# A sigmoid rewritten as one plus a hyperbolic tangent, with the row exponentials spread over the slots, in a fused attention and soft mixture kernel

## The diff under test

The sigmoid becomes a hyperbolic tangent of half the argument; sigmoid(a) is (1 + tanh(a / 2)) / 2. The half goes into the scale of `gate_q`. The one becomes a column: the sum of the gated values over the 512 keys of a batch, for every head dimension. GpSimd adds the four chunks of gated values with three 128x256 additions a batch (`add_values`), TensorE sums over the partitions with two one-column matmuls (`sum_values`), VectorE copies the result out of PSUM with a factor of two (`copy_value_sum`), and the product with `gate_q` subtracts that column first (the sign is in the factor of minus a half). Each row exponential moves to a slot of its own, after that slot's last activation of scores; the two column exponentials stay in slot j = 2. The residual input `xr` has two buffers where it had four, its load comes one slot later, and so does the addition of `bo`, which is now in the slot just before the one in which VectorE reads it.

```diff
@@ buffers and load (SP)
-        xr = sb("xr", [P, 4, D])
+        xr = sb("xr", [P, 2, D])
+        value_acc = sb("value_acc", [P, KC, P])
...
+        value_sum_ps = f0[:, D + H:D + H + 2]
...
-                    c = s - 2
+                    c = s - 3
                     if chunk_ok(c):
-                        if c >= 4:
-                            sp.wait_ge(y_step, per_slot(i, 3 * (c - 4) + 1, 3))
-                        sp.dma_start(xr[:, c % 4, :], x_rows[bass.ds(per_slot(i, c * P, P), P), :])\
-                            .then_inc(xr_loaded[c % 4], 16)
+                        if c >= 2:
+                            sp.wait_ge(y_step, per_slot(i, 3 * (c - 2) + 1, 3))
+                        sp.dma_start(xr[:, c % 2, :], x_rows[bass.ds(per_slot(i, c * P, P), P), :])\
+                            .then_inc(xr_loaded[c % 2], 16)
@@ GpSimd
+                def add_values(i, c):
+
+                    b, j = c // TC, c % TC
+                    split = lambda k: vpad[:, b % 2, k, :, :].rearrange("p a (o d) -> p a o d", d=HD)[:, :, 0:3:2, :]
+                    total = value_acc[:, :, :].rearrange("p k (a o d) -> p (k a) o d", o=2, d=HD)
+                    pool.wait_ge(v_gated, per_slot(i, c + 1))
+                    if j == 1 and b >= 1:
+                        pool.wait_ge(value_sum_ready, per_batch(i, b))
+                    if j > 1:
+                        pool.wait_ge(value_acc_step, per_batch(i, 3 * b + j - 1, 3))
+                    nc.gpsimd.tensor_tensor(total, split(0) if j == 1 else total, split(j), ALU.add).then_inc(value_acc_step, 1)
...
-                    c = s - 3
+                    c = s - 4
...
-                        pool.wait_ge(xr_loaded[c % 4], per_batch(i, 16 * (c // 4 + 1), 16))
-                        nc.gpsimd.tensor_tensor(xr[:, c % 4, :], xr[:, c % 4, :], bo_all[:], ALU.add)\
+                        pool.wait_ge(xr_loaded[c % 2], times(i, 16 * (c // 2 + 1), 16 * LOOP_SLOTS // 2))
+                        nc.gpsimd.tensor_tensor(xr[:, c % 2, :], xr[:, c % 2, :], bo_all[:], ALU.add)\
                             .then_inc(xb_ready, 1)
... (xrn, unchanged)
+                    if chunk_ok(s + 3) and s % TC != 1:
+                        add_values(i, s + 3)
@@ ScalarE
-                        nc.scalar.activation(res[:, u, 2 * t:2 * t + 2, :], score_ps[t][:, :, :], ACT.Sigmoid,
-                                             bias=-THRESH * SHARP, scale=SHARP).then_inc(sig_done, 1)
+                        nc.scalar.activation(res[:, u, 2 * t:2 * t + 2, :], score_ps[t][:, :, :], ACT.Tanh,
+                                             bias=-THRESH * SHARP / 2, scale=SHARP / 2).then_inc(sig_done, 1)
...
+                def row_softmax(i, c):
+                    b, t = c // TC, c % TC
+                    act.wait_ge(log_step, per_slot(i, c + 1))
+                    if b >= 2 and t == 0:
+                        act.wait_ge(crec_ready, per_batch(i, b - 1))
+                    nc.scalar.activation(logit[:, b % 2, t, :], logit[:, b % 2, t, :], ACT.Exp, scale=-1.0,
+                                         bias=rmin[:, b % 2, t:t + 1], accum_out=csum[:, b % 2, t:t + 1]).then_inc(row_exp, 1)
+
+                def column_softmax(i, b):
+                    act.wait_ge(soft_max, per_batch(i, b + 1))
+                    for k in range(KC):
+                        nc.scalar.activation(logitT[:, b % 2, k, :], logitT[:, b % 2, k, :], ACT.Exp, scale=-1.0,
+                                             bias=cmin[:, k:k + 1], accum_out=esum[:, b % 2, k:k + 1]).then_inc(col_exp, 1)
...
+                    if attn and chunk_ok(s - 7):
+                        row_softmax(i, s - 7)
                     b = s // TC - 2
-                    if batch_ok(b) and j == 2:
-                        ... (4 row and 2 column exponentials in one burst)
+                    if batch_ok(b) and j == 2 and attn:
+                        column_softmax(i, b)
@@ TensorE
+                    if c >= 9 and c % TC == 1:
+                        pe.wait_ge(value_sum_copied, per_batch(i, c // TC - 1))   # in project_v
...
+                def sum_values(i, b):
+
+                    pe.wait_ge(value_acc_step, per_batch(i, 3 * (b + 1), 3))
+                    pe.wait_ge(v_shifted, per_slot(i, min(TC * b + 8, NCH)))
+                    for half in range(KC):
+                        last = nc.tensor.matmul(value_sum_ps[:, half:half + 1], value_acc[:, half, :], minus_half[:, 0:1],
+                                                start=True, stop=True)
+                    last.then_inc(value_sum_ready, 1)
...
+                    if attn and j == 1:
+                        sum_values(i, b)
                     if chunk_ok(s + 7):
                         project_v(i, s + 7)
@@ VectorE
-                    nc.vector.tensor_tensor(coll[:, b % 2, half, :], coll_ps[:, :], gate_q[:, half, :], ALU.mult)\
+                    dve.wait_ge(value_sum_copied, per_batch(i, b + 1))
+                    nc.vector.scalar_tensor_tensor(out=coll[:, b % 2, half, :], in0=coll_ps[:, :], scalar=value_sum[:, half:half + 1],
+                                                   in1=gate_q[:, half, :], op0=ALU.subtract, op1=ALU.mult)\
                         .then_inc(coll_done, 1)
+
+                def copy_value_sum(i, b):
+
+                    dve.wait_ge(value_sum_ready, per_batch(i, b + 1))
+                    if b >= 1:
+                        dve.wait_ge(coll_done, per_batch(i, 2 * b, 2))
+                    nc.vector.tensor_scalar(value_sum[:], value_sum_ps, 2.0, None, ALU.mult).then_inc(value_sum_copied, 1)
```

More of the change, by code:

```diff
@@ L136, in seq_block_kernel @@
         mu_whole = res[:, 2, 1, :].rearrange("p (k n) -> p k n", k=KC)
+        value_sum = sb("value_sum", [P, 2])
         gate_q = sb("gate_q", [P, 2, T])
         coll = sb("coll", [P, 2, 2, T])
-        xr = sb("xr", [P, 4, D])
+        xr = sb("xr", [P, 2, D])
+        value_acc = sb("value_acc", [P, KC, P])
         y = sb("y", [P, 2, D])
@@ L198, in seq_block_kernel @@
         x_loaded = [sem(f"x_loaded{k}") for k in range(4)]
-        xr_loaded = [sem(f"xr_loaded{k}") for k in range(4)]
+        xr_loaded = [sem(f"xr_loaded{k}") for k in range(2)]
         x1_stored = [sem(f"x1_stored{k}") for k in range(2)]
@@ L218, in seq_block_kernel @@
         logT_ready, logT_copied = sem("logT_ready"), sem("logT_copied")
-        soft_max, soft_exp, esum_ready, crec_ready = sem("soft_max"), sem("soft_exp"), sem("esum_ready"), sem("crec_ready")
+        soft_max, esum_ready, crec_ready = sem("soft_max"), sem("esum_ready"), sem("crec_ready")
+        row_exp, col_exp = sem("row_exp"), sem("col_exp")
+        value_sum_ready, value_sum_copied = sem("value_sum_ready"), sem("value_sum_copied")
+        value_acc_step = sem("value_acc_step")
         disp_turned = sem("disp_turned")
@@ L718, in slot @@
                             act.wait_ge(coll_done, per_batch(i, 2 * (b - 1) + half + 1, 2))
-                        nc.scalar.activation(gate_q[:, half, :], f1[:, :], ACT.Copy, scale=1.0 / (GATE_SCALE * W_SCALE * W_SCALE))\
+                        nc.scalar.activation(gate_q[:, half, :], f1[:, :], ACT.Copy, scale=0.5 / (GATE_SCALE * W_SCALE * W_SCALE))\
                             .then_inc(gate_copied, 1)
@@ L747, in slot @@
                             hidden_gelu(0, a)
+                    if not attn and chunk_ok(s - 7):
+                        row_softmax(i, s - 7)
+                    if not attn and batch_ok(b) and j == 2:
+                        column_softmax(i, b)
                 def hidden_gelu(g, a):
@@ L1046, in hidden_layer @@
                             pe.wait_ge(v_shifted, NCH)
+                            pe.wait_ge(value_sum_copied, B)
                         else:
@@ L1300, in residual @@
                         dve.wait_ge(xb_ready, per_slot(i, c + 1))
-                        nc.vector.tensor_tensor(y[:, c % 2, :], wo_bank(c), xr[:, c % 4, :], ALU.add).then_inc(y_step, 1)
+                        nc.vector.tensor_tensor(y[:, c % 2, :], wo_bank(c), xr[:, c % 2, :], ALU.add).then_inc(y_step, 1)
                     if step == 1:
@@ L1361, in split_combine @@
                 def split_combine(i, b):
-                    dve.wait_ge(soft_exp, per_batch(i, 6 * b + TC, 6))
+                    dve.wait_ge(row_exp, per_batch(i, TC * (b + 1), TC))
                     if b >= 1:
@@ L1374, in column_max @@
                     if b >= 1:
-                        dve.wait_ge(soft_exp, per_batch(i, 6 * b, 6))
+                        dve.wait_ge(col_exp, per_batch(i, KC * b, KC))
                     nc.vector.tensor_reduce(cmin[:], logitT[:, b % 2, :, :], AX_X, ALU.min).then_inc(soft_max, 1)
                 def normalise_dispatch(i, b):
-                    dve.wait_ge(soft_exp, per_batch(i, 6 * (b + 1), 6))
+                    dve.wait_ge(col_exp, per_batch(i, KC * (b + 1), KC))
+                    dve.wait_ge(row_exp, per_batch(i, TC * (b + 1), TC))
```

(2 more changed lines are left out.)

## What the kernel has to compute

```python
x_norm = layernorm(x) * ln_w + ln_b                      # x: (16, 512, 256), 16 heads of 16
q, k = l2norm(heads(x_norm @ Wq)), l2norm(heads(x_norm @ Wk));  v = heads(x @ Wv)
align = einsum('bhtd,bhsd->bhts', q, k)
resonance = sigmoid((align - THRESH) * SHARP)            # no softmax over s
modulation = resonance * gate_q[..., :, None] * gate_k[..., None, :]
collapse = einsum('bhts,bhsd->bhtd', modulation, v)
x1 = layernorm(x + collapse @ Wo + bo)
logits = einsum('bnd,des->bnes', l2norm(layernorm(x1)), l2norm(mu))
dispatch = softmax(logits, axis=1)                       # over the 512 tokens: column exponentials
combine = softmax(logits.reshape(B, N, E * S), axis=-1)  # over the 256 slots: row exponentials
slot_in = einsum('bnd,bnes->besd', xn, dispatch)         # then a gelu expert per e, combined back
out = layernorm(x1 + ffn(slot_in, combine))
```

## Where the time went without the edit

| quantity | before |
| --- | --- |
| time, median of 3 (lowest to highest) | 1041.84 us (1038.3 to 1042.39) |
| the profiled execution's own time | 1038.26 us |
| its span in the trace | 1036.5 us |
| busy: PE, DVE, ACT, POOL | 866.1, 783.3, 724.0, 749.4 us |
| mean granted TensorE clock | 0.936 of full speed |
| chain that ended last, by engine | POOL 26%, issue 25%, PE 21%, ACT 13%, DVE 12% |

### Its profile

How to read it: one execution, slowest core, us unless ns; L and a number is a source line. 1 busy time by engine, 2 the same in 40 slices (tenths; PEclk the granted TensorE clock), 3 DMA queues, 4 the chain that set the end, 5 groups by cost and what they waited for, 6 DMA issues and landing times.

```text
span 1036.5 us, 20300 instructions
## 1 busy us (share of the span) xinstructions
PE 866.1 (84%) x5940; PEld 350.2 (34%) x5940; DVE 783.3 (76%) x2345; ACT 724.0 (70%) x1041; POOL 749.4 (72%) x1195
## 2 busy tenths in 40 slices
PE   4479999788888888888889798888888978896875
PEld 2222333233333232323334233323332323354553
DVE  6666789787887787877887688788786954577755
ACT  0268878778686858686777678686868796853664
POOL 4997899786878778786878687878877842435544
PEclk9679999998989899999999899999999989998998
DMA  4353545364746455455646364646564658286993
GB/s 115 78 106 77 102 94 111 77 133 106 133 112 125 99 113 123 101 127 106 138 87 129 74 132 112 126 97 129 113 115 105 127 117 159 67 226 195 292 360 108
DMA packets 328022, 130.78 MB, mean 126 GB/s; under 512 B 280032, under 2 KB 323840, under 8 KB 327936
## 3 DMA queue, kind: packets, MB, share of 16 engines
q1 hardware_dynamic: 317152, 120.23, 52.5%
q10 hardware_dynamic: 10784, 9.58, 2.9%
HBM read 37.49 MB, written 25.17 MB: 60 GB/s over the span
## 4 chain that ended last, share of the span: by engine, by line
POOL 26%; issue 25%; PE 21%; ACT 13%; DVE 12%; DMA 1%; POOLq 1%; SPq 1%; ACTq 0%; DVEq 0%
POOL rn L507 8%; ACT res L662 7%; PE coll_ps L853 6%; PE f L879 4%; PE score L836 3%; POOL xr L580 3%; PE f L976 2%; POOL rstd L507 2%; POOL yrstd L507 2%; PE b L931 2%; POOL xrn L507 2%; PE b L879 1%; PE score L1080 1%; ACT res L773 1%; DVE obn L1552 1%
## 5 line engine op out<-in xcount | busy, mean ns | idle before, releaser
L662 ACT ACTIVATE res<-score 128x1024 f32<-128x1024 f32 x512 | 490.1, 1028 | 136.0 <-PE score L836 135.4
L507 POOL TENSOR_TENSOR rn<-sums,minus_half 128x32 f32<-128x32 f32 x64 | 360.5, 5632 | 30.3 <-DVE sums L1247 30.3
L853 PE MATMUL coll_ps<-res,vpad 128*32 128x512 f32 x2048 | 271.2, 609 | 0.0
L836 PE MATMUL score<-stack 64*128 64x512 f16 x1024 | 178.0, 401 | 72.7 <-ACT res L662 71.7
L836 PEld LDWEIGHTS score<-stack 64*128 64x128 f16 x1024 | 38.5, 94 | 243.6 <-ACT res L662 194.9
L879 PE MATMUL f<-wqk_hi,zT 128*128 128x512 f16 x256 | 91.4, 399 | 0.0
L513 POOL TENSOR_TENSOR yvar<-ymv,ln_eps 128x1 f32<-128x1 f32 x64 | 14.7, 230 | 100.0 <-DVE ymv L1308 99.2
L879 PE MATMUL f<-wv_hi,zT 128*128 128x272 f16 x256 | 69.0, 329 | 20.6 <-DVE v_raw L1227 18.8
L1243 DVE TENSOR_REDUCE sums<-sqg 128x32 f32<-128x512 f32 x64 | 43.6, 682 | 49.9 <-ACT sqg L708 49.9
L853 PEld LDWEIGHTS coll_ps<-res,vpad 128*32 128x32 f32 x2048 | 45.1, 109 | 87.0 <-issue 67.0
L507 POOL TENSOR_TENSOR xrn<-xss,minus_half 128x1 f32<-128x1 f32 x64 | 39.1, 610 | 47.8 <-DVE xss L1337 47.8
(11 more groups left out here) (184 smaller groups left out, 1750.0 us busy)
## 6 DMA issues: line engine op xcount, KB each, us to landing
xs<-in_L_attn_x_dram SPq DMA_DIRECT2D x64, 128.0 KB, 3.0
xr<-in_L_attn_x_dram SPq DMA_DIRECT2D x64, 128.0 KB, 2.3
x_scratch<-x SPq DMA_DIRECT2D x64, 128.0 KB, 2.1
combine_scratch<-combT SPq DMA_DIRECT2D x16, 512.0 KB, 3.5
out_dram<-res ACTq DMA_DIRECT2D x16, 512.0 KB, 4.5
stack<-x_scratch SPq DMA_DIRECT2D x8, 512.0 KB, 5.7
stack<-combine_scratch SPq DMA_DIRECT2D x8, 512.0 KB, 6.3
res<-x_scratch SPq DMA_DIRECT2D x8, 512.0 KB, 6.4
```

Source lines behind the costliest of these rows:

```text
L507: return nc.gpsimd.tensor_tensor(dst, src, minus_half[:, 0:n], ALU.pow)
L662: nc.scalar.activation(res[:, u, 2 * t:2 * t + 2, :], score_ps[t][:, :, :], ACT.Sigmoid, bias=-THRESH * SHARP, scale=SHARP).then_inc(sig_d ...
L836: last = nc.tensor.matmul(score_ps[t][:, odd, :], stack[rows, b % 2, 1, pair, k * P:(k + 1) * P], stack[rows, b % 2, 0, pair, :], start=Tr ...
L853: last = nc.tensor.matmul(coll_ps[32 * q:32 * q + 32, :], vpad[:, b % 2, k, pair, HD * odd:HD * odd + 2 * HD], res[:, 2 * (w // 2) + q // ...
```

## Timing with the edit

Run time stayed within half a per cent, down by 0.46%.

Over 20 runs of each, the kernel went from 1040.18 us (median, 1037.64 to 1044.35) to 1035.88 us (1031.77 to 1039.71): 0.9954 of the time before, 95% interval 0.9941 to 0.9967. It is 4.3 us faster, where 13 us were forecast. The profiled execution of the kernel after took 1039.71 us, at the upper edge of its runs, so its span (1037.9 us) is no shorter than that of before (1036.5 us); the medians give the gain, the trace gives its make-up.

The account below looks back on a forecast made before the run. The prediction took the chain of waits around the burst to run on GpSimd (norms, `rn`, VectorE's releasing work). A gain of 15 to 25 us less 6 gave 9 to 19, taken as 13: 1029 us, range 1006 to 1050.

Parts of the forecast that it names:

- the gain of 15 to 25 us: Burst inside the attention: GpSimd and VectorE allow 1.1 us for each of 14 bursts, 15 us; TensorE's wait at most 25 us.
- the charge of 6 us: GpSimd: 0.3 us a batch for the additions' excess and 0.1 us for the late xr addition, over 16 batches.
- That tangent and exponential share a table: ScalarE: if both live in one table, 30 loads of 1.283 us go, 38 us of ScalarE, most of it off the chain.
- What the burst was worth: ScalarE's burst: 1.11 us of GpSimd's stand before the next rn, at most 1.82 us of TensorE's wait; 15 to 25 us.
- What the late addition would cost: GpSimd: the xr addition now ends just before VectorE reads it; charged 0.1 us a batch.
- That the 48 additions of gated values would hide: GpSimd: additions up to 1.43 us each stand where it waits for VectorE's moments; only 0.3 us a batch excess charged.
- The rival: GpSimd: three additions a batch stretch its loop in full, 48 times about 1 us, about 1075 us; chance of slower 0.19.
- That the row exponentials leave the burst: ScalarE: with one shared table, three of four row exponentials leave the burst; counted within the 15 to 25 us gain.

## Afterwards

### Why the prediction was right in direction and too high in size

**What was measured, and its main cause.** The change took the kernel from 1040.18 to 1035.88 us, where 1029 was forecast. It holds a gain of 35 us and gives 30 of it back. The gain: with the tangent alone in the kernel before (the one and the half left out of the result), the time was 1006.07 us against 1041.07, because 29 of 33 table loads of 1.283 us went. The main loss: the addition of `bo` to the residual input moved to the slot just before VectorE reads it, behind the 5.6 us power on GpSimd (`rn`, the reciprocal square roots of 128x32 values). With that input handled as before (four buffers, loaded and added to one slot earlier), the changed kernel took 1014.56 us, so the late handling costs 21.3 us. The column of summed values costs the other 8 us: 1014.56 us with it, 1006.50 us with the tangent and the spread exponentials alone.

The direction was in part luck. Both terms of the sum were too small, the gain of 15 to 25 us and the charge of 6 us, and their errors partly cancel: a gain of 15 to 25 us less the 30 us that were lost would have been a slower kernel.

**That tangent and exponential share a table: right.** The loads went from 33 to 4 (29 less, where 30 were forecast), and the busy time of ScalarE fell by 38.5 us.

**What the burst was worth: too low.** The prediction took 15 to 25 us: from the 1.11 us that GpSimd stood before the power behind each burst, and 1.82 us of TensorE as a bound. The first was the right size for that slot (from one power to the next 14.01 us before and 12.77 with the tangent alone), but the next slot gained 1.00 us as well (15.85 to 14.85). VectorE itself had stood 49.9 us for ScalarE's squares, and the tangent alone cut that to 18.4 us. The timeline of VectorE before, behind one burst:

```profile
520.61 0.69 DVE L1243 TENSOR_REDUCE sums<-sqg 128x32 f32<-128x512 f32 x1 [3.06 <-ACT sqg L708]
...
530.78 0.42 DVE L1301 TENSOR_TENSOR y<-b,xr 128x256 f32<-128x256 f32 x1
```

VectorE works in order, and between these two lines its timeline shows no wait, so the late squares made everything behind them late, into the next slot: in these slots `y` started on average 9.83 us after the start of the power, and with the tangent alone 8.82 us. That wait was not read. The whole came to 35 us.

**What the late addition would cost: the step that failed.** The prediction saw that it would end just before its reader, VectorE's `y`, and charged 0.1 us a batch, with no row behind that figure. Over 16 batches it came to 1.0 us a batch for the place of the addition alone (16.8 us) and to 1.3 us with the two buffers and the later load (21.3 us). VectorE stood for the addition in 24 slots, 27.3 us in all. In the trace before, the reader's time varied with the slot's place j in its batch of four: in slots j = 1 it started on average 5.39 us after the start of the power, before the 5.64 us at which GpSimd is through with it and can begin an addition of 0.73 us. The timeline before, in one such slot (the addition is for the next slot's `y`):

```profile
495.74 5.66 POOL L507 TENSOR_TENSOR rn<-sums,minus_half 128x32 f32<-128x32 f32 x1
...
500.98 0.41 DVE L1301 TENSOR_TENSOR y<-b,xr 128x256 f32<-128x256 f32 x1
...
501.38 0.73 POOL L580 TENSOR_TENSOR xr<-xr,bo_all 128x256 f32<-128x256 f32 x1
```

There, an addition for this `y`, placed behind the power, must end after the reader is due. It adds up to 1.26 us, and they stand in the loop of moments, norms and next power: from one power to the next these slots took 13.25 us with the change and 12.22 us with the residual input handled as before. In slots j = 2 the reader was due only at 6.55 us, and the waits there cost nothing (12.78 and 12.83 us). With only that placement changed (four buffers and the early load kept), the time was 1031.32 us and the wait 29.7 us, so it is the place in GpSimd's order that costs (16.8 of the 21.3 us); what two buffers and the later load add is at most 4.6 us and not clear of the spread of the runs.

**That the 48 additions of gated values would hide: right, as far as the runs show.** The charge was 0.3 us a batch, 5 us in all. With `xr` handled as before, the kernel took 1014.56 us with the additions and 1015.88 without 45 of them; a difference of a few microseconds would not be seen in these runs. All 48 are 37 us of work, and they shortened GpSimd's wait for VectorE's moments from 97.2 to 63.6 us. The rival, that the additions stretch GpSimd's loop in full to 1075 us, did not happen.

**That the row exponentials leave the burst: no gain of their own.** With the tangent already in, spreading them gave 1006.50 us for 1006.07.

**Not in the sum: what else the column adds.** The prediction charged the additions alone. With the copy and the longer product on VectorE and the two matmuls, the column came to some 8 us (1006.50 us without it, 1014.56 with it); which of its parts takes them stays open.

### What to carry to other kernels

When a step moves closer to its reader, compare its new end with the reader's start slot by slot, and not on average. Ask which long instruction stands in front of it on its in-order engine: here the step was 0.73 us, but behind a power of 5.6 us, and its place alone cost 16.8 us. Work of the same size placed in a wait that is there anyway cost nothing that could be measured, so the place of an instruction in its engine's order can matter more than its length. To size a burst, read every engine that stands for it, also one that is not on the chain at that point.

### What the runs showed of the hardware

A table load was the 1.283 us of its record and no more: in the kernel before, the sigmoid ended at 509.92, the load ran from 509.93, and the exponential began at 511.23. The Trainium skill puts a drain of about 1380 ns beside each load (ScalarE: Activation LUTs, section What ACT_TABLE_LOAD costs). In this trace no such time is seen between the instructions around a load, and the measurement decides: 29 loads of 1.283 us are 37 us, and the tangent alone saved 35 us. The tangent itself took as long as the sigmoid, 1028 ns for 128x1024 in both.
